# Three-layer CIN: the native tile of layer 2's second group becomes a split tile that VectorE subtracts, and layer 1's two products per chunk one instruction

## The edit

Of layer 2's four groups the second (position 2) had one native tile and three that GpSimd subtracts. Now it has none that is native: three tiles are split with GpSimd's subtraction, and the fourth is split with VectorE's. Its high and low parts lie in `zh_fourth` and `zl_fourth`, which position 6 uses too, and its product in bank 0 of `zx_ps`. Layer 1's four products of a chunk, written before by two instructions of two tiles (the split ones first), are written by one of four; TensorE no longer waits for the second of them.

```diff
-SPLIT = {1: (2,), 2: (3, 3, 3, 3), 3: (3, 4, 3, 4)}
-BY_DVE = {1: (1,), 2: (1, 0, 1, 0), 3: (1, 1, 1, 1)}
+SPLIT = {1: (2,), 2: (3, 4, 3, 3), 3: (3, 4, 3, 4)}
+BY_DVE = {1: (1,), 2: (1, 1, 1, 0), 3: (1, 1, 1, 1)}
 DRAIN_SPLIT, DRAIN_BY_DVE = (3, 3, 3, 3), (1, 0, 1, 0)
-ZX_BANK = {0: 0, 1: 1, 3: 0, 5: 0, 6: 1, 7: 0, 8: 1}
-FOURTH = {6: 0, 8: 1}
+ZX_BANK = {0: 0, 1: 1, 2: 0, 3: 1, 5: 0, 6: 1, 7: 0, 8: 1}
+FOURTH = {2: 0, 6: 0, 8: 1}
 X_TILE = {2: 3, 3: 3}
-POOL_TILE = {1: (2,), 2: (1, 1, 1, 1), 3: (1, 0, 1, 0)}
+POOL_TILE = {1: (2,), 2: (1, 0, 1, 1), 3: (1, 0, 1, 0)}
...
-                if layer > 1:
-                    multiply(z[:, slot, 0:end, :], factor, others[:, 0:end, :]).then_inc(z_ready, 1)
-                else:
-                    pool = POOL_TILE[layer][g]
-                    multiply(z[:, slot, native:end, :], factor, others[:, pool:pool + end - native, :]
-                             ).then_inc(z_ready, 1)
+                multiply(z[:, slot, 0:end, :], factor, others[:, 0:end, :]).then_inc(z_ready, 1)
                 if by_dve and layer > 1:
...
-                if layer == 1:
-                    multiply(z[:, slot, 0:native, :], factor, others[:, 0:native, :]).then_inc(z_front_ready, 1)
...
-                        pe.wait_ge(z_front_ready, q + 1)
+                        pe.wait_ge(z_front_ready, natives_before(q) + 1)
...
-                    if layer == 1:
-                        pe.wait_ge(z_front_ready, c + natives_before(q))
```

## What the kernel has to compute

```python
def _cin(x0, conv_params, split_flags):          # x0: 512 samples x 32 fields x 16, float32
    x = x0
    for (W, b), split in zip(conv_params, split_flags):     # three layers, split: True, True, False
        z = jnp.einsum('bhd,bmd->bhmd', x, x0).reshape(B, h * x0.shape[1], D)
        xk = jax.nn.relu(jnp.einsum('oc,bcd->bod', W, z) + b[None, :, None])
        if split:
            half = xk.shape[1] // 2
            x, xk = (xk[:, :half], xk[:, half:])
        else:
            x = xk
        results.append(xk)
    return jnp.sum(jnp.concatenate(results, axis=1), axis=2)
y = _cin(...) @ Wo.T + bo                        # Wo: 1 x 256
```

## Baseline

| | |
|---|---|
| median of 3 runs | 451.72 us |
| profiled execution, its own time | 451.78 us |
| its span | 449.9 us |
| granted TensorE clock, mean | 0.996 of full speed |
| PE busy | 441.2 us (98%) |
| VectorE (DVE) busy | 420.3 us (93%) |
| GpSimd (POOL) busy | 395.2 us (88%) |
| ScalarE (ACT) busy | 329.0 us (73%) |
| layer 1's product, 128x1024 out of `x_ps` and `shifted` | 1215 ns each, two per chunk |
| largest groups: zl by POOL L680 / products by DVE L729 into z | 386.8 us / 247.1 us |

### Its profile

One profiled execution on the slowest core, in us unless ns is written; L12 is line 12 of the kernel. 1 busy time (PEld: TensorE's weight loads), 2 busy tenths in 40 slices (PEclk: granted clock), 3 DMA queues, 4 the chain that ended last, 5 costly groups with the idle time before them and its releaser, 6 DMA issues.

```text
span 449.9 us, 6363 instructions
## 1 busy us (share of the span) xinstructions
PE 441.2 (98%) x1637; PEld 305.0 (68%) x1637; DVE 420.3 (93%) x404; ACT 329.0 (73%) x434; POOL 395.2 (88%) x145
## 2 busy tenths in 40 slices
PE   8999969999999999999999999999999999999998
PEld 4644646777777677777777777777777777776774
DVE  3879849999999999999999999999999999999997
ACT  4754638878788696878869687886968788686662
POOL 0161759999999999999999999999999999998995
PEclk9999998999999999999999999999999999999999
DMA  7969998997949689595868959596894954621100
GB/s 252 265 128 225 215 222 182 217 217 157 236 103 215 125 197 199 122 205 117 210 140 190 206 118 208 114 211 141 181 215 111 215 110 99 142 60 34 35 13 2
DMA packets 20881, 71.49 MB, mean 159 GB/s; under 512 B 5763, under 2 KB 5891, under 8 KB 16772
## 3 DMA queue, kind: packets, MB, share of 16 engines
q1 hardware_dynamic: 20868, 71.33, 70.8%
HBM read 55.32 MB, written 0.00 MB: 123 GB/s over the span
## 4 chain that ended last, share of the span: by engine, by line
PE 81%; DVE 6%; DMA 5%; issue 3%; ACT 2%; SPq 2%; POOL 1%; DVEq 0%; POOLq 0%
PE y_ps L1008 20%; PE y_ps L997 14%; PE y_ps L1015 14%; PE y_ps L999 14%; PE y_ps L1003 8%; PE y_ps L1019 4%; DVE z L729 3%; PE y_ps L975 3%; DMA a_rep<-x_sb 3%; DMA b_fac<-xt_dram 2%; ACT zh L576 1%; SPq L403 1%; DVE a_rep L714 1%; PE y_ps L940 1%; POOL zl L680 1%
## 5 line engine op out<-in xcount | busy, mean ns | idle before, releaser
L680 POOL TENSOR_TENSOR zl<-z,zh 128x1024 fp32r<-128x1024 f32 (+1 forms) x135 | 386.8, 2897 | 30.5 <-ACT zh L576 30.2
L729 DVE TENSOR_TENSOR z<-a_ps,b_fac 128x1536 f32<-128x1536 f32 (+3 forms) x138 | 247.1, 1799 | 15.3 <-ACT a_ps L482 6.4
L576 ACT ACTIVATE zh<-z 128x1024 fp32r<-128x1024 f32 (+1 forms) x135 | 168.6, 1249 | 88.2 <-DVE z L729 87.8
L1015 PE MATMUL y_ps<-zl,w_high 128*128 128x512 f32 x330 | 140.1, 520 | 0.5 <-POOL zl L680 0.5
L997 PE MATMUL y_ps<-zh,w_high 128*128 128x512 f32 x330 | 130.3, 395 | 4.0 <-ACT zh L576 4.0
L999 PE MATMUL y_ps<-zh,w_low 128*128 128x512 f32 x330 | 129.1, 391 | 0.0
L1015 PEld LDWEIGHTS y_ps<-zl,w_high 128*128 128x128 f32 x330 | 62.0, 189 | 58.8 <-issue 48.6
L1008 PE MATMUL y_ps<-z,w_raw 128*128 128x512 f32 x188 | 95.8, 591 | 0.0
L997 PEld LDWEIGHTS y_ps<-zh,w_high 128*128 128x128 f32 x330 | 62.0, 188 | 18.5 <-issue 4.9
L999 PEld LDWEIGHTS y_ps<-zh,w_low 128*128 128x128 f32 x330 | 62.0, 188 | 14.3 <-issue 0.5
L729 DVE TENSOR_TENSOR zx_ps<-a_ps,b_fac 128x512 f32<-128x512 f32 x86 | 59.3, 690 | 0.0
(11 more groups left out here) (78 smaller groups left out, 310.2 us busy)
## 6 DMA issues: line engine op xcount, KB each, us to landing
b_fac<-xt_dram SPq DMA_DIRECT2D x52, 512.0 KB, 8.0
shifted<-xt_dram SPq DMA_DIRECT2D x60, 256.0 KB, 4.0
a_rep<-x_sb SPq DMA_DIRECT2D x91, 128.0 KB, 2.4
b_fac<-xt_dram SPq DMA_DIRECT2D x16, 256.0 KB, 9.8
a_rep<-x_sb SPq DMA_DIRECT2D x62, 64.0 KB, 2.1
shifted<-xt_dram SPq DMA_DIRECT2D x60, 64.0 KB, 4.2
shifted<-x_dram SPq DMA_DIRECT2D x2, 512.0 KB, 5.8
w_raw<-w_dram SPq DMA_DIRECT2D x1, 640.0 KB, 8.4
```

Of the source, the lines that this page charges most:

```text
L576: nc.scalar.activation(zh[:, slot, 0:end - native, :], z[:, slot, native:end, :], ACT.Copy).then_inc(zh_ready, 1)
L680: nc.gpsimd.tensor_tensor(zl[:, slot, 0:end - native, :], z[:, slot, native:end, :], zh[:, slot, 0:end - native, :].bitcast(F32), ALU.subtract
L729: return nc.vector.tensor_tensor(dst, factor.unsqueeze(1).to_broadcast(list(dst.shape)), others, ALU.mult)
L1015: mm = nc.tensor.matmul(y, wh[layer][:, w, :], zl[:, slot, t, :], start=False, stop=end_here)
```

## Timing with the edit

Slower: a run takes 0.54% more time than it did.

The changed kernel takes 454.77 us (median of 9 runs, 453.79 to 455.98) beside 452.64 us for the kernel before (9 runs, 451.58 to 453.70). The ratio is 1.0054, with a 95% interval of 1.0034 to 1.0073: slower, by half a per cent. The profiled execution took 455.98 us, span 454.1 us, granted TensorE clock 0.992.

What follows compares the result with a forecast made beforehand. TensorE was taken to bound at 26.37 us per iteration; its 0.17 us saving would be cancelled by VectorE rising to 26.39 us, and start and drain would about balance, giving 452.0 us, no change, range 450.0 to 455.0 us.

Steps and rivals of the forecast that it cites:

- the sizes of the pieces: Per iteration, VectorE's second group goes from 2.20 to 2.87 us and its sum from 25.79 to 26.39; GpSimd keeps 25.82.
- the bound passes from TensorE at 26.37 us to VectorE at 26.39 us: In mid-run iterations TensorE shortens by 0.17 to 26.20 us while VectorE reaches 26.39 us, so the iteration hardly moves.
- that the drain gives back what the start costs: The weights' extra rounding at the start costs a few tenths of a us; the drain gives back about as much.
- that GpSimd's wait of 0.56 us would mostly go: GpSimd's 0.56 us wait for the second group's high parts mostly goes, as that product is ready 0.5 us earlier.
- The counter-case: With a 3-slot ring VectorE keeps 0.25 us of waits per iteration, making 455.7 us; slower by over 0.5% had 0.26.
- Layer 1's single product is harmless: Layer 1's later signal does no harm: GpSimd takes it up about 2 us after its high parts are made.

## Review

### Why the prediction was off: a loop through four engines, not the fullest engine

I had forecast 452.0 us and no change, from the sums of each engine's work; measured were 454.77 us beside 452.64 us, a ratio of 1.0054 (1.0034 to 1.0073). An iteration is one round of nine groups of tiles, at positions 0 (layer 1) to 8; the change gave VectorE one more subtraction in it, for the group at position 2. The groups' buffers are a ring of 3 slots: position 3's product goes into the slot that layer 1's tiles held. A split tile has a high part, which ScalarE rounds, and a low part, which GpSimd or VectorE subtracts; a native tile goes to TensorE as it is. 454.77 us lies inside my range of 450.0 to 455.0 us, but slower by over 0.5% had a chance of only 0.26.

**The main cause.** VectorE's new subtraction of position 2 stands between the products of positions 3 and 4, and that stretch is part of a loop: GpSimd's subtractions of positions 4 to 8 (15.2 us), TensorE's end of position 8 and layer 1 up to its native tiles (3.9 us), VectorE's products of positions 3 and 4 with what stands between them (5.8 us), ScalarE's rounding (1.6 us), and GpSimd again: 26.53 us. By the same sum it was 0.60 us shorter before, 25.93 us, hidden under TensorE's 26.37 us. Now it is the longest thing in the iteration, though no engine is full, and the mean iteration went from 26.35 to 26.53 us. With only VectorE's reduction moved out of that stretch, and no work removed, the time fell from 454.77 to 452.2 us, a ratio to the kernel before of 1.0002 (0.9987 to 1.0017). With only TensorE's order in layer 1 turned round, so that it frees the slot earlier, it fell to 452.8 us, 1.0019 (1.0003 to 1.0035). In both, VectorE's wait was gone and the iteration was 26.31 and 26.32 us. The same move of the reduction in the kernel before brought nothing (452.65 us, 1.0015, 0.9998 to 1.0033), so it isn't a gain of its own. The length of the loop is added up from one iteration's rows; that it sets the pace is what these kernels show.

**Right: the sizes of the pieces.** That VectorE would grow by about 0.6 us per iteration and come out near TensorE's 26.4 us was right in kind. Its work proved to be 26.27 us (the iteration of 26.54 less one wait of 0.27), not 26.39. Some 0.06 us of that were in the kernel before: there the reduction ahead of position 4's product takes 0.65 us from start to start, afterwards 0.59 us, and I had counted all of it as work. The rest is in hundredths over 26 instructions. GpSimd kept 25.8 us, as said.

**The step that failed: "the bound passes from TensorE at 26.37 us to VectorE at 26.39 us".** It took the iteration for the largest of the engines' sums. By VectorE's true sum that rule gives 26.27 us, a small gain, and this is nearly what the two reordered kernels show per iteration (26.31 us). As built, the iteration lies 0.27 us above it. Eleven iterations of 0.18 us make 2.0 us of the about 3 us that the change costs at equal granted clock (454.63 beside 451.51 us at 0.996).

**A smaller term that failed: that the drain gives back what the start costs.** Behind the last layer-1 subtraction the changed kernel took 67.8 us, the kernel before 66.9 us. These 0.9 us are most of the rest of the 3 us. The start's cost doesn't stand out in the traces: the first layer-1 subtraction of the middle part comes at 66.78 us before and at 67.33 us after, but at 66.31 us with the reduction moved.

**Also wrong: that GpSimd's wait of 0.56 us would mostly go.** The wait before position 2 did go, since that product is ready earlier. But the subtraction holds back position 4's four-tile product, and there GpSimd waits 0.8 us, where before it waited 0.56 us ahead of position 2. I followed the change at its own position and not at the next product behind it.

**The counter-case was the right one.** That VectorE would keep some 0.25 us of wait per iteration in a ring of 3 slots was put as the strongest way to slower, at 455.7 us. The wait is 0.27 us. The 0.25 us was a guess, not worked out from the loop, so its closeness is luck, and it was added to a VectorE sum that was 0.12 us too high. The case was given too little weight, because I checked that each release comes early enough in the old schedule, and didn't add up the path from one release back to itself.

**Layer 1's single product is harmless, as forecast.** With two products again and the rest of the change kept, the iteration was 26.56 us and the ratio 1.0076 (1.0049 to 1.0103), no better than with one. VectorE's own work is 0.07 us longer there and its wait about as much shorter (0.21 us), which is how an engine behaves when something else sets the pace.

**What the profile's shares could tell.** TensorE was busy for 98% of the span before and after, and in the middle of the run every slice reads full, while its weight loads waited 33 times for GpSimd's low parts between 100 and 400 us, some 2.4 us more than such loads stand idle anyway. The Trainium skill, in "Perfetto Trace Analysis", section "Identifying the Most-Contended Engine", says that matmul busy share is not a good measure of how close a kernel is to roofline, because pipelined instructions look smaller in the trace. This case's trace agrees that the share is a poor guide, with 98% on both sides of the loss; the reason isn't shown by it. The same page, under "Optimization Strategy", says that a gap which repeats can mean too few buffers for the next tile. The repeated 0.27 us before position 3's product is such a gap: it ends when a slot of the ring of 3 comes free. But it went without any more slots, by either of the two changes of order told above. More slots weren't tried.

**What stays open.** In the profiled runs the part behind the last layer-1 subtraction took 67.8 us after the change, 67.3 us with the reduction moved, and 66.9 us before. With the reduction moved the eleven iterations are 0.4 us shorter in all than before, and this longer end takes the 0.4 us back. Why it is longer wasn't looked into.

### What to carry to other kernels

Where several engines are busy for over 95% of an iteration and hand a small ring of buffers round, the largest engine sum is only a lower bound. Add up the path from a slot's release, through every engine, back to the same release, and ask whether the new work lies on it; the place of one instruction of 0.6 us in VectorE's order decided over 2.6 us here. When a wait shows up in such a loop, moving unrelated work off the loop, or turning the order on the engine that frees the slot, is a cheap remedy, as it was here, and also the test.

### What the runs showed that was not expected

The same matmuls in an unbroken chain didn't always take the same time: with the reduction moved in the kernel before, the mean iteration was 26.43 us and not 26.35 us, at a granted clock that read 1.00 over that whole stretch in both. This is one trace of each, and the cause is open; but 0.3% is as much as the effect that I tried to forecast.

The times fall into two groups by the granted clock of the whole run, 0.996 and 0.992, and these lie 1.2 us apart in the kernel before (451.51 and 452.72 us). In the two traces the clock differs between 64 and 72 us (0.81 and 0.76 beside 0.55 and 0.60), right behind a stretch in which TensorE stood idle for 4.0 and 4.2 us, waiting for ScalarE's high parts. With an effect of 3 us, the share of runs in each group moves a median noticeably.

The other surprise is how exactly the loop repeats: in the changed kernel one iteration after the other took between 26.54 and 26.59 us from 120.67 us on, with the same wait at the same place.
